# Attention denominators from three bfloat16 parts, output banks opened by their first product, keys and attributes added bank by bank

## What was changed

- The weights of a group (`weight`, float32) are split into three bfloat16 parts that sum to them: ScalarE rounds the first from PSUM, VectorE subtracts it, ScalarE rounds the second, VectorE writes the third. The denominators are then one bfloat16 product a tile, with 24 stationary columns (three parts by eight heads) and the upper halves of the float32 masks as the moving operand, behind the message products of the bank and no more ahead of them.
- The small products with `blank` that opened each bank are gone: the bank's first message product and first denominator product have `start=True`. The column that two banks share is handled by a scale of 0 or 1 (`begun`, from a new table `joint`) on the old value in `acc`.
- Keys are turned and attributes added bank by bank, where both banks' keys were turned first.
- The offsets and the first nodes come in one transfer, `begun` in one more, and `rel` in one where there were two. The heads' rows of `acc` are 24, and the last stage sums them with `row_head`.

```diff
+                nc.vector.tensor_tensor(joint_t[:], prev_t[:, :, 0:1], dst_t[:, :, 0:1], ALU.is_equal)
...
                 def load_rel(n):
                     i = n.slot
                     wait_alone(sp, pick_ready[B - 1], n.plus(-3).count(), passed)
-                    for h in range(2):
-                        sp.dma_start(rel[h * ED:(h + 1) * ED, i, :], rel_flat[bass.ds(n.g * AP, AP)].rearrange(
-                            "(a e) -> a e", a=1).to_broadcast([ED, AP])).then_inc(rel_in[i], 16)
+                    sp.dma_start(rel[:, i, :], rel_flat[bass.ds(n.g * AP, AP)].rearrange(
+                        "(a e) -> a e", a=1).to_broadcast([P, AP])).then_inc(rel_in[i], 16)
 
...
                     wait_alone(sp, den_kept[B - 1], n.plus(-3).count(), passed)
                     tiles = bass.ds(n.g * A, A)
                     sp.dma_start(neg_rel[:, i, :], neg_cols[:, tiles]).then_inc(words_in[i], 16)
-                    sp.dma_start(window[:, i, :], firsts[tiles].rearrange("(a t) -> a t", a=1)).then_inc(words_in[i], 16)
-                    sp.dma_start(shift[:, i, :], offs[tiles].rearrange("(a t) -> a t", a=1)).then_inc(words_in[i], 16)
+                    sp.dma_start(window[:, i, :, :], spans[:, tiles].rearrange("(a w) t -> a w t", a=1)).then_inc(words_in[i], 16)
+                    sp.dma_start(begun[:, i, :], joint[tiles].rearrange("(a t) -> a t", a=1).to_broadcast([P, A])
+                                 ).then_inc(words_in[i], 16)
 
...
                         for s in range(S):
                             nc.tensor.matmul(ke_ps[k][:, s, :], kv[:, slot, k * S + s, 0:D], ident[:], start=(s == 0),
                                              stop=False, is_transpose=True)
-                    for k in range(2):
                         half = slice(k * ED, (k + 1) * ED)
                         nc.tensor.matmul(ke_ps[k][:].rearrange("p s e -> p (s e)"), we[half, :],
                                          attr_t[half, :, :].rearrange("p s e -> p (s e)"), start=False, stop=True
...
                 def gather_ends(n):
-                    wait(pe, weight_ready, n.plus(-1).count())
+                    wait(pe, third_part, n.plus(-1).count(2))
                     pe.wait_ge(ends_ready, n.count())
                     nc.tensor.matmul(ends_ps, row_head[:], ends[:], start=True, stop=True).then_inc(turn_done, 1)
 
...
                                      ).then_inc(turn_done, 1)
 
                 def spread_drop(n):
-                    pe.wait_ge(drop_ready, n.count())
+                    pe.wait_ge(peak_done, n.count(**DROP_MADE))
                     nc.tensor.matmul(drop_ps[:, 0:1], head_of_t[:], drop[:], start=True, stop=True)
-                    nc.tensor.matmul(drop_ps[:, 1:2], den_of_t[:], drop[:], start=True, stop=True
+                    nc.tensor.matmul(drop_ps[:, 1:2], row_head_t[:], drop[:], start=True, stop=True
                                      ).then_inc(turn_done, 1)
...
                 def out_bank(c, k):
                     pe.wait_ge(words_in[c.slot], c.landed(48))
                     pe.sem_inc(passed, 1)
-                    pe.load(regs, shift[0:1, c.slot, k * S:(k + 1) * S])
-                    past, *later = [pe.snap(r, min_val=0, max_val=top) for r, top in zip(regs, (SP - 1,) + (SP - P,) * 3)]
+                    later = load_starts(pe, regs, window[0:1, c.slot, 1, k * S + 1:(k + 1) * S], SP - P)
+                    columns = [slice(0, P)] + [bass.ds(at, P) for at in later]
                     wait(pe, out_kept[k - 1], c.plus(-(k == 0)).count())
                     wait(pe, den_kept[k - 1], c.plus(-(k == 0)).count())
-                    for i in range(2):
-                        if k == 0 and not c.is_from(1):
-                            nc.tensor.matmul(out_ps[:, 1 - i, :].rearrange("p (s e) -> p s e", e=P), blank[:],
+                    if k == 0 and not c.is_from(1):
+                        for i in range(2):
+                            nc.tensor.matmul(out_ps[:, i, :].rearrange("p (s e) -> p s e", e=P), blank[:],
                                              blank[:].rearrange("p (a e) -> p a e", a=1).to_broadcast([P, S, P]),
                                              start=True, stop=True)
-                        else:
-                            nc.tensor.matmul(out_ps[:, 1 - i, 0:1], blank[:], blank[:, 0:1], start=True, stop=True)
-                        nc.tensor.matmul(out_ps[:, 1 - i, bass.ds(past, 1)], blank[:], blank[:, 0:1],
-                                         start=False, stop=True, skip_group_check=True)
                     pe.wait_ge(msg_ready[k], c.count())
                     pe.wait_ge(put_ready[k], c.count())
                     msg = messages_of(c, k)
-                    columns = [slice(0, P)] + [bass.ds(at, P) for at in later]
                     for s in range(S):
-                        lanes = slice(s * Q + k * H, s * Q + (k + 1) * H)
-                        nc.tensor.matmul(out_ps[0:H, 1, columns[s]], weight[:, c.slot, lanes],
-                                         put[:, k % 2, s, :], start=False, stop=True, skip_group_check=True)
+                        nc.tensor.matmul(out_ps[:, 0, columns[s]], msg[:, s, :], put[:, k % 2, s, :],
+                                         start=(s == 0), stop=True, skip_group_check=True)
+                    if k == 0:
+                        pe.wait_ge(third_ready, c.count())
+                    ones = put[:, k % 2].bitcast(BF16).rearrange("p s (e w) -> p s e w", w=2)[:, :, :, 1]
                     for s in range(S):
-                        mm = nc.tensor.matmul(out_ps[:, 0, columns[s]], msg[:, s, :], put[:, k % 2, s, :],
-                                              start=False, stop=True, skip_group_check=True)
+                        mm = nc.tensor.matmul(out_ps[0:3 * H, 1, columns[s]],
+                                              third[:, s * B + k].rearrange("p w h -> p (w h)"), ones[:, s, :],
+                                              start=(s == 0), stop=True, skip_group_check=True)
                     mm.then_inc(out_done[k], 1)
...
+                def rest_of(c):
+                    dve.wait_ge(third_part, c.count(2, 1))
+                    wait(dve, third_ready, c.plus(-1).count())
+                    nc.vector.tensor_tensor(rest[:].rearrange("p (t h) -> p t h", h=H),
+                                            weight[:, c.slot, :].rearrange("p (t h) -> p t h", h=H),
+                                            third[:, :, 0, :], ALU.subtract).then_inc(rest_ready, 1)
+
+                def last_part(c):
+                    dve.wait_ge(third_part, c.count(2))
+                    nc.vector.tensor_tensor(third[:, :, 2, :], rest[:].rearrange("p (t h) -> p t h", h=H),
+                                            third[:, :, 1, :], ALU.subtract).then_inc(third_ready, 1)
...
-                    nc.vector.tensor_tensor(column, column, out_ps[:, :, 0:1], ALU.add).then_inc(joined, 1)
-                    nc.vector.tensor_copy(acc[:, 1, bass.ds(first + 1, SP - 1)], out_ps[:, 1, 1:SP]
+                    nc.vector.scalar_tensor_tensor(out=column, in0=column, scalar=begun[:, c.slot, k * S:k * S + 1],
+                                                   in1=out_ps[:, :, 0:1], op0=ALU.mult, op1=ALU.add).then_inc(joined, 1)
+                    nc.vector.tensor_copy(acc[0:3 * H, 1, bass.ds(first + 1, SP - 1)], out_ps[0:3 * H, 1, 1:SP]
                                           ).then_inc(den_kept[k], 1)
...
+                def first_part(n):
+                    wait(act, out_done[B - 1], n.plus(-1).count())
+                    nc.scalar.activation(third[:, :, 0, :], weight_ps.rearrange("p (t h) -> p t h", h=H), ACT.Copy
+                                         ).then_inc(third_part, 1)
+
+                def second_part(n):
+                    act.wait_ge(rest_ready, n.count())
+                    nc.scalar.activation(third[:, :, 1, :], rest[:].rearrange("p (t h) -> p t h", h=H), ACT.Copy
+                                         ).then_inc(third_part, 1)
...
                     if mid:
                         messages(n, 0)
+                        rest_of(n)
                     if new:
                         picks(m, 2)
+                    if mid:
+                        last_part(n)
+                    if new:
                         products(m, 0)
                     if mid:
-                        carry_decay(n)
+                        first = first_of(n, 0)
+                        carry_decay(n, first)
                         messages(n, 1)
...
                     if mid:
                         exponents(n)
                         weight_copy(n)
+                        first_part(n)
                     if new:
                         q_drain(m, 1)
+                    if mid:
+                        second_part(n)
...
-                    heads = den_lane[:].rearrange("l (h a) -> l a h", a=DH)[:, 0, :]
```

(71 more changed lines are left out.)

33 lines of the change are left out of this document (11 added, 22 removed).

## The program it belongs to

```python
def _L1_gnn_ref(x, edge_attr, Wq, bq, Wk, bk, Wv, bv, We, be, Wo, bo, edge_index):
    q, k, v = ...                      # x @ W + b, (n, H, DH)
    e = (edge_attr @ We + be).reshape(-1, H, DH)
    q_dst = q[dst]
    k_src = k[src]
    logits = ((q_dst * k_src).sum(-1) + (q_dst * e).sum(-1)) * SCALE
    m = jax.ops.segment_max(logits, dst, num_segments=n)
    ex = jnp.exp(logits - m[dst])
    denom = jax.ops.segment_sum(ex, dst, num_segments=n)
    attn = ex / denom[dst]
    messages = attn[..., None] * v[src]
    out = jax.ops.segment_sum(messages, dst, num_segments=n)
    return out.reshape(n, D) @ Wo + bo
```

## Where the time went without the edit

| what | value |
|---|---|
| time, median of three runs | 11516.54 us (11512.66 to 11520.42) |
| the profiled execution, time and span | 11522.04 us, 11520.4 us |
| PE, PEld busy | 7415.2 us (64%), 6056.0 us (53%) |
| DVE, ACT busy | 4904.0 us (43%), 3699.0 us (32%) |
| POOL busy | 8293.6 us (72%) |
| attention stage, 7500 to 8500 us: PE, DVE, ACT, POOL busy | 937.95, 538.48, 546.44, 667.48 of 1000 us |
| the same stretch: granted clock, DMA share | 0.94, 0.73 |

### One profiled run, no edit

One profiled execution on the slowest core, in us unless ns is written; L12 is line 12 of the kernel. 1 busy time (PEld: TensorE's weight loads), 2 busy tenths in 40 slices (PEclk: granted clock), 3 DMA queues, 4 the chain that ended last, 5 costly groups with the idle time before them and its releaser, 6 DMA issues. The chain is left out here.

```text
span 11520.4 us, 230901 instructions
## 1 busy us (share of the span) xinstructions
PE 7415.2 (64%) x51824; PEld 6056.0 (53%) x51824; DVE 4904.0 (43%) x18944; ACT 3699.0 (32%) x8640; POOL 8293.6 (72%) x6569
## 2 busy tenths in 40 slices
PE   2444444444444444444444799999999999999998
PEld 1433433334334343343343577777777777777776
DVE  2333333333333333333335655555555555555554
ACT  1111111111111111111111355555555555555554
POOL 2888888888888888888885566666666666666661
PEclk7666666666666666666667899999999999999996
DMA  9666666666666666666666777777777777777772
GB/s 212 106 106 105 106 106 105 106 106 106 106 105 106 106 105 107 106 106 106 105 106 160 207 188 188 188 188 188 187 188 188 189 188 187 187 188 188 188 191 70
DMA packets 2237267, 1663.39 MB, mean 144 GB/s; under 512 B 734324, under 2 KB 1995062, under 8 KB 2236630
## 3 DMA queue, kind: packets, MB, share of 16 engines
q0 software_dynamic: 628992, 668.10, 34.9%
q1 hardware_dynamic: 1602018, 962.01, 30.4%
q10 hardware_dynamic: 5877, 29.94, 0.7%
HBM read 1374.52 MB, written 284.53 MB: 144 GB/s over the span
## 5 line engine op out<-in xcount | busy, mean ns | idle before, releaser
L499 POOL DMA_INDIRECT rel_sum<-sums,row x3224 | 5006.2, 1553 | 1189.5 <-issue 707.8
L1130 POOL DMA_INDIRECT kv<-kv_rows,src_idx x3232 | 3208.8, 993 | 1599.2 <-issue 931.1
L450 PE MATMUL coef_ps<-same,spread 128*128 128x128 f32 x6448 | 1627.2, 436 | 3544.7 <-DVE spread L415 2896.1
L450 PEld LDWEIGHTS coef_ps<-same,spread 128*128 128x128 f32 x6448 | 1420.0, 325 | 3718.6 <-DVE spread L415 3063.5
L429 DVE TENSOR_TENSOR row<-moved,src_col 128x8 int32<-128x8 f32 x403 | 69.3, 172 | 3782.6 <-DMA rel_sum<-sums,row 3782.5
L478 ACT ACTIVATE sums<-sum_ps 128x512 f32<-128x512 f32 x806 | 437.7, 594 | 2896.9 <-DMA rel_sum<-sums,row 2895.5
L472 ACT ACTIVATE coef<-coef_ps 128x512 f32<-128x512 f32 x806 | 481.3, 597 | 2274.6 <-PE coef_ps L450 2274.6
L415 DVE TENSOR_SCALAR spread<-iota_n,rel_col,w_col 128x128 f32<-128x128 f32 x3224 | 1209.1, 380 | 0.0
L411 DVE SCALAR_TENSOR_TENSOR same<-src_bc,src_col,later 128x128 f32<-128x128 f32 x3224 | 1115.8, 346 | 177.6 <-DVE row L429 162.6
L1465 ACT ACTIVATE put<-iota_n,at_neg_rel 128x128 f32<-128x128 f32 x3232 | 1026.7, 393 | 243.3 <-PE out_ps L1239 242.1
L1239 PE MATMUL out_ps<-put,kv 128*128 128x128 f32 x6464 | 1029.4, 307 | 0.0
(11 more groups left out here) (180 smaller groups left out, 8327.7 us busy)
## 6 DMA issues: line engine op xcount, KB each, us to landing
q_win<-q_rows SPq DMA_DIRECT2D x3232, 64.0 KB
src_bc<-src_flat SPq DMA_DIRECT2D x403, 512.0 KB, 4.1
x_win<-in_x SPq DMA_DIRECT2D x3224, 64.0 KB
rel<-rel_flat SPq DMA_DIRECT2D x404, 256.0 KB
attr<-in_edge_attr SPq DMA_DIRECT2D x804, 128.0 KB
kv<-kv_rows,src_idx POOLq DMA_INDIRECT x3232
mark<-marks SPq DMA_DIRECT2D x808, 64.0 KB
rel_sum<-sums,row POOLq DMA_INDIRECT x3224, 3.4
```

What stands on the lines that cost most here:

```text
L450: last = nc.tensor.matmul(coef_ps[k][:, i, :], spread[:, b, j, :], same[:, b, j, :], start=True, stop=True)
L499: pool.indirect_dma_start(out=rel_sum[r], out_offset=bass.IndirectOffsetOnAxis(ap=row[:, b, j:j + 1], axis=0), in_=sums[:, b, j, :], in_of ...
L1130: pool.indirect_dma_start(out=kv[:, 2 * i + u, j, :], out_offset=None, in_=kv_rows, in_offset=bass.IndirectOffsetOnAxis(ap=src_idx[:, i, t ...
```

## Timing with the edit

Change in run time: +0.11%.

The changed kernel takes 11530.86 us (median of 32 runs, 11518.48 to 11538.77), the kernel before 11517.66 us (median of 32 runs); the ratio is 1.0011, 95% interval [1.0006, 1.0017]. So it is about 13 us slower, where 404 us of gain were forecast, and outside the range of 10,950 to 11,270 us.

What follows compares the result with a forecast made beforehand. TensorE sets 23.9 us a group and would fall to 20.5 us, but SyncE's issuing was expected to bound it at about 21.9 us. 2.0 us saved times 202 groups is 404 us: 11,110 us, range 10,950 to 11,270.

Steps and rivals of the forecast that it cites:

- the step on the keys: Attention stage, keys turned bank by bank: claimed only to let the first product start about 0.5 us earlier.
- The saving: TensorE's banks in the attention stage, without openings and with bfloat16 denominators: 0.85 us a bank, 3.4 us a group.
- the bound of 0.4 us: New denominator products of a bank: four bfloat16 passes, at most 0.4 us, from the bfloat16 load of 0.10 us.
- the way to the other side: Attention stage: idler TensorE gets the low clock more; 0.1 more lost gives 24.3 us a group, 11,600 us; slower 0.03.
- The floor by the queues: Attention stage: SyncE's own work, 22.3 us a group less 0.6 us for rel, ends the gain at about 21.9 us.

Runs made afterwards that it cites:

- the pair on the same rows: The kernel before, its order kept, with both attribute products reading the lower 64 rows, so bank 1 gets bank 0's attributes: 11694.98 us, 1.0153 of before.

## Afterwards

### Why the prediction was wrong

A group is 16 tiles of 128 edges in four banks; its two half groups have two banks each. TensorE's granted clock is at 2.4 GHz (full) or 1.2 GHz (low). The prediction said: denominators in bfloat16 and no openings take 3.4 us a group off TensorE, the keys' new order only lets a product start earlier, the loads' issuing then holds a group at 21.9 us, and 404 us are saved. The kernel became 13 us slower (11530.86 us against 11517.66 us).

**The main cause** is the step on the keys, which took back 2.4 of the 3.9 us a group that the change saves on TensorE. "Keys bank by bank only lets the first product start about 0.5 us earlier" priced an order of instructions at nothing. In the kernel before, the two attribute products of a half group ran side by side on the two halves of TensorE's rows: a pair was over in 1.06 us, where one product alone holds the engine 1.05 us. Bank by bank each runs alone. With that order alone put into the kernel before, it took 11955.54 us, 434 us more, and a group at full clock 25.02 us instead of 22.62 us. With the old order put back into the changed kernel it took 11191.06 us, 340 us less.
**The saving was sized nearly right, a little low.** 3.4 us were forecast for the four banks of a group, 3.94 us were measured in the groups at full clock (9.15 to 5.21 us). A bfloat16 product with 24 columns starts about every 0.06 us in the records, and four of them hold the engine 0.24 to 0.33 us, under the bound of 0.4 us.

**A cost that the prediction did not see: reading three offset words.** Ahead of each bank TensorE loads the offsets of its tiles into registers. With three words that takes 0.77 us where four took 0.33 us, and ahead of the group's last bank the engine's queue is empty, so it is idle meanwhile. The changed kernel with four words read from the start of the bank's quarter, as before, and nothing else altered, took 11313.14 us, 218 us less. 0.62 us a group of that is idle time at full clock, the rest the clock.

**The clock takes what is left.** At full clock the terms so far leave 0.25 us of gain a group: 3.94 us saved on the banks, 2.41 us lost on the keys, 0.89 us of longer waits ahead of two banks, most of it the register load, and 0.39 us of the rest. The prediction named the low clock as the way to the other side, with 0.1 of the clock lost. In the changed kernel it hardly moved (3.4 us of a group at 1.2 GHz, 3.1 us before), and that alone turned the 0.25 us into none. But with the old order of the keys and the four words both back in the changed kernel (11175.65 us), a group at full clock is 19.5 us and its mean 22.16 us, with the clock at 0.85. With the waits of the changed kernel filled by products of zeros the clock was 1.00 from 7,500 to 10,500 us and the time 11221.53 us. So about 300 of the 404 us could have been had without mending anything else. The clock falls in and behind one place of the group: in all the kernels that lose it nearly all low stretches begin 3.0 to 7.5 us after VectorE's backward scan of the group, when TensorE has waited for the carries and drops that VectorE makes from it (1.18 us ahead of the carries in the changed kernel).

The Trainium skill says in "TensorE: Matmul & The Clock Gate", Part 1, that the gate follows how busy the engine has been, and under "A second HAM failure mode" that short idle times between bursts make it swing. These traces agree: the clock was 0.85 to 0.98 in the kernels with the waits open, and 1.00 in the one with them filled.

**The floor by the queues was not what ended the gain, but its size was about right.** The prediction let SyncE's issuing of loads hold a group at 21.7 to 21.9 us. SyncE's queue waited for TensorE for 249.2 us of 3,000 in the changed kernel, against 197.5 us before, so it held nothing up. Even in the fastest kernel, with both faults mended, TensorE waited for a query window 2.1 us of 3,000. There SyncE's queue waits only 16.6 us, so its own work is 22.0 us of a group of 22.16 us. A shorter group would meet it at once; that was not tried.

The last 13 us are small terms of several signs: preparation is 4 us longer (the first scan starts at 6497.9 us, before at 6493.8 us), the 201 steps between the scans are 10.6 us longer and what follows them 11 us shorter. That is 4 us between the two profiled executions, of which the one before lies 4 us above its median and the one after 4 us below; the other 9 us of the medians are in neither profile.

### What to carry to other kernels

Before products are reordered, look whether neighbours overlap: set their count times their mean against their busy time together. Here the product of the two was over twice the busy time. Two products with a contraction of 64 on different rows were cheap only next to each other, and four turns of keys placed between them ended that.

Split a group into its time at full clock and its time at the low one, and make a ledger of starts at full clock; here a gain of 3.9 us and losses of 3.7 us, which all but cancel in the mean, stand there side by side. Where TensorE must wait each round for a chain on another engine, work that it can do without harm in the wait, even products of zeros, can be worth more than a shorter product elsewhere: here 309 us.

A register load that TensorE meets with an empty queue is on the path; read again what it costs when its number of words or its first word changes. And when a fault is mended, look at what stands next: the four words were worth 218 us alone and 15 us, not clear of the noise, once the keys' old order was back.

### What the runs showed of the hardware that was not expected

- Two float32 products of 64 rows and 512 columns take 1.06 us as a pair on different row halves, 1.91 us on the same half, and 1.05 us each when apart.
- TensorE's register load of three words from the second of a quarter took 0.77 us, of four words from its start 0.33 us; which of the two differences counts stays open.
- A microsecond at 1.2 GHz costs 0.40 to 0.47 us of a group in the kernels that have groups at either clock (slope of a straight line through the groups).
- More work on TensorE gave part of its cost back through the clock (the pair on the same rows: 1.71 us more at full clock, 0.81 us more in the mean), and less work lost part of its gain (old key order and four words together: 2.8 us less at full clock by its three such groups, 1.7 us less in the mean). Why the low part of a group went from 0.8 to 6.7 us just so from kernel to kernel was not settled; that it goes when the idle stretch is filled was shown in the changed kernel alone.
